# Linear scans of the recurrence over both feature halves at once, and three first products of the expert sum on ScalarE

### Which function is being tuned?

```python
def wkv(w, u, k, v):                      # per sequence, scanned over time
    def step(carry, kv):
        aa, bb, pp = carry
        kk, vv = kv
        ww = u + kk
        p = jnp.maximum(pp, ww)
        e1 = jnp.exp(pp - p)
        e2 = jnp.exp(ww - p)
        y = (e1 * aa + e2 * vv) / (e1 * bb + e2)
        ww2 = pp + w
        p2 = jnp.maximum(ww2, kk)
        e1 = jnp.exp(ww2 - p2)
        e2 = jnp.exp(kk - p2)
        return ((e1 * aa + e2 * vv, e1 * bb + e2, p2), y)
...
# attention: x = x + (sigmoid(r) * wkv(-exp(time_decay), time_first, k, v)) @ Wo.T, of _layernorm(x)
...
logits = jnp.einsum('bsd,ed->bse', x1, router_w) + router_b
top_v, top_i = lax.top_k(logits, TOPK)
top_w = jax.nn.softmax(top_v, axis=-1)
rw = jnp.sum(jax.nn.one_hot(top_i, E, dtype=x1.dtype) * top_w[..., None], axis=-2)
ye = jax.nn.silu(jnp.einsum('bsd,eod->bseo', x1, expert_w) + expert_b)
combined = jnp.einsum('bse,bseo->bso', rw, ye)
moe_out = jnp.einsum('bsd,od->bso', combined, out_w) + out_b
h = _rmsnorm(x1 + moe_out, norm_w)
ff = jax.nn.gelu(jnp.einsum('bsd,hd->bsh', h, ff_down_w) + ff_down_b, approximate=False)
ff = jnp.einsum('bsh,dh->bsd', ff, ff_up_w) + ff_up_b
return h + ff
```

### Which lines change?

The tiles `aa` and `bb` lose the extra column between the two feature halves, and each linear scan runs over both halves in one instruction of 1024 elements. The factor at the first token of the second half is the exponential of a number near -1e38, so it is zero and starts the second half afresh. In the steady pass the scan of `aa` moves behind the copy of the logits and that of `bb` behind the first search for the largest, the statistics of the next sequence's layer norm (`stats_front`) move to where the first scan was, and no scan is left at the two other places. ScalarE writes the first product (`rw[:, t, 0:1]` times expert 0) for the token tiles 1, 2 and 3; tile 0 stays on VectorE. The semaphore `combined` counts 29 sums for a sequence in place of 32, and `comb_begun` counts the three products of ScalarE.

```diff
@@ -124,8 +124,8 @@
         gd = sb("gd", [P, H, T])
         sd = sb("sd", [P, H, T])
         ev = sb("ev", [P, H, T])
-        aa = sb("aa", [P, H, 1 + T])
-        bb = sb("bb", [P, H, 1 + T])
+        aa = sb("aa", [P, 1 + H * T])
+        bb = sb("bb", [P, 1 + H * T])
         num = sb("num", [P, H, T])
         den = sb("den", [P, H, T])
         tr = sb("tr", [P, H, T])
@@ -237,7 +237,8 @@
         tanh_ready = sig("tanh_ready", 1)
         expert_done = sig("expert_done", NT * NG)
         ye_ready = sig("ye_ready", NT * NG)
-        combined = sig("combined", NT * NE)
+        combined = sig("combined", NT * (NE - 1) + 1)
+        comb_begun = sig("comb_begun", NT - 1)
         t3_done = sig("t3_done", NT)
         combt_ready = sig("combt_ready", NT)
         moe_done = sig("moe_done", 2)
@@ -263,6 +264,10 @@
         EARLY_CONST = 5
         BIAS_CONST = 6
         DVE_CONST = BIAS_CONST + 3
+
+        def sums(t, n):
+
+            return t * (NE - 1) + n + 1
 
         def on(seq):
 
@@ -467,7 +472,7 @@
 
                 def turn_combined(seq, t):
 
-                    te.wait_ge(combined.sem, combined.at(seq, NE * (t + 1)))
+                    te.wait_ge(combined.sem, combined.at(seq, sums(t, NE - 1)))
 
 
                     if t < 2:
@@ -762,10 +767,22 @@
                         i = t * NG + grp
                         act.wait_ge(expert_done.sem, expert_done.at(f, i + 1))
 
-                        if combined.rises(f, EPG * (i + 1 - NY)):
-                            act.wait_ge(combined.sem, combined.at(f, EPG * (i + 1 - NY)))
+                        if i >= NY:
+                            old_t, old_grp = (i - NY) // NG, (i - NY) % NG
+                            act.wait_ge(combined.sem, combined.at(f, sums(old_t, EPG * old_grp + EPG - 1)))
+                        elif on(g):
+                            act.wait_ge(combined.sem, combined.at(g))
                         act.activation(ye[:, i % NY, :], pe[:, i % 2, :], ACT.Silu,
                                        scale=1.0 / WSCALE).then_inc(ye_ready.sem, 1)
+
+                def begin_combined(t):
+
+                    act.wait_ge(route.sem, route.at(f))
+                    act.wait_ge(ye_ready.sem, ye_ready.at(f, t * NG + 1))
+                    if on(g):
+                        act.wait_ge(t3_done.sem, t3_done.at(g, t + 1))
+                    act.activation(comb[:, t, :], ye[:, t * NG % NY, 0:C], ACT.Identity,
+                                   scale=rw[:, t, 0:1]).then_inc(comb_begun.sem, 1)
 
                 def copy_combined(seq, t):
                     act.wait_ge(t3_done.sem, t3_done.at(seq, t + 1))
@@ -978,6 +995,7 @@
                         silus(i // NG, (i % NG,))
                         if on(n):
                             normalise_front((i - 2,))
+                    begin_combined(1)
                     silus(1, (2,))
                 if on(n):
                     copy_front()
@@ -991,8 +1009,11 @@
                         fade(0, 1)
                     for i in range(1, NG + 1):
                         silus(2 + i // NG, (i % NG,))
+                        if i == 1:
+                            begin_combined(2)
                         if on(b):
                             normalise_proj((i - 1,))
+                    begin_combined(3)
                     silus(3, (1,))
                 if on(b):
                     copy_proj()
@@ -1034,8 +1055,8 @@
                 v.memset(xt1[:, h, 0:1], 0.0)
                 v.memset(xt2[:, h, 0:2], 0.0)
                 v.memset(pp[:, h, 0:1], NEG_INF)
-                v.memset(aa[:, h, 0:1], 0.0)
-                ins = v.memset(bb[:, h, 0:1], 0.0)
+            v.memset(aa[:, 0:1], 0.0)
+            ins = v.memset(bb[:, 0:1], 0.0)
             ins.then_inc(early_const.sem, 1)
             dve.wait_ge(decay_exp.sem, 1)
             v.tensor_scalar(decay[:], decay[:], -1.0, None, ALU.mult).then_inc(early_const.sem, 1)
@@ -1072,32 +1093,35 @@
                                            op0=ALU.mult, op1=ALU.subtract).then_inc(wel_ready.sem, 1)
 
             def body(g, f, b, a, n):
+                flat = lambda x: x[:].rearrange("p h t -> p (h t)")
+                shifted = lambda x: x[:, 0:H * T].rearrange("p (h t) -> p h t", h=H)
+
                 def wkv_step(i):
                     if i == 0:
                         dve.wait_ge(e2_ready.sem, e2_ready.at(a))
                         dve.wait_ge(v_ready.sem, v_ready.at(a))
                         v.tensor_tensor(ev[:], gd[:], vv[:], ALU.mult).then_inc(wkv.sem, 1)
-                    elif i in (1, 2):
-                        h = i - 1
-                        dve.wait_ge(e1_ready.sem, e1_ready.at(a, h + 1))
+                    elif i == 1:
+
+                        dve.wait_ge(e1_ready.sem, e1_ready.at(a))
                         dve.wait_ge(wkv.sem, wkv.at(a, 1))
-                        v.tensor_tensor_scan(aa[:, h, 1:1 + T], fd[:, h, :], ev[:, h, :], 0.0, ALU.mult,
-                                             ALU.add).then_inc(wkv.sem, 1)
-                    elif i in (3, 4):
-                        h = i - 3
-                        v.tensor_tensor_scan(bb[:, h, 1:1 + T], fd[:, h, :], gd[:, h, :], 0.0, ALU.mult,
-                                             ALU.add).then_inc(wkv.sem, 1)
+                        v.tensor_tensor_scan(aa[:, 1:], flat(fd), flat(ev), 0.0, ALU.mult,
+                                             ALU.add).then_inc(wkv.sem, 2)
+                    elif i == 3:
+
+                        v.tensor_tensor_scan(bb[:, 1:], flat(fd), flat(gd), 0.0, ALU.mult,
+                                             ALU.add).then_inc(wkv.sem, 2)
                     elif i == 5:
 
                         dve.wait_ge(sg_ready.sem, sg_ready.at(a))
                         dve.wait_ge(wkv.sem, wkv.at(a, 5))
                         if on(b):
                             dve.wait_ge(rwkv_ready.sem, rwkv_ready.at(b))
-                        v.scalar_tensor_tensor(out=den[:], in0=bb[:, :, 0:T], scalar=1.0, in1=sd[:],
+                        v.scalar_tensor_tensor(out=den[:], in0=shifted(bb), scalar=1.0, in1=sd[:],
                                                op0=ALU.subtract, op1=ALU.mult).then_inc(wkv.sem, 1)
                     elif i == 6:
 
-                        v.tensor_tensor(num[:], aa[:, :, 0:T], vv[:], ALU.subtract).then_inc(wkv.sem, 1)
+                        v.tensor_tensor(num[:], shifted(aa), vv[:], ALU.subtract).then_inc(wkv.sem, 1)
                     elif i == 7:
                         dve.wait_ge(wkv.sem, wkv.at(a, 7))
                         v.tensor_tensor(num[:], num[:], sd[:], ALU.mult).then_inc(wkv.sem, 1)
@@ -1276,7 +1300,8 @@
                     v.tensor_tensor(xh[:], x2t[:], hh[:], ALU.add).then_inc(xh_ready.sem, 1)
                 if on(a):
                     wkv_step(0)
-                    wkv_step(1)
+                if on(n):
+                    stats_front()
                 if on(f):
                     for h in range(H):
                         dve.wait_ge(s1_ready.sem, s1_ready.at(f, h + 1))
@@ -1287,10 +1312,6 @@
                         if on(g):
                             dve.wait_ge(moe_done.sem, moe_done.at(g))
                         v.tensor_tensor(x1l[:, h, :], x1[:, h, :], x1h[:, h, :], ALU.subtract).then_inc(x1l_ready.sem, 1)
-                if on(n):
-                    stats_front()
-
-
                 if on(f):
                     wide = lambda x: x.unsqueeze(2).to_broadcast([P, NT, NE])
 
@@ -1317,7 +1338,7 @@
                         dve.wait_ge(route.sem, route.at(g))
                     v.tensor_copy(lg[:], pk[:, 0, 0:NT * NE].rearrange("p (t e) -> p t e", e=NE)).then_inc(logits_read.sem, 1)
                 if on(a):
-                    wkv_step(2)
+                    wkv_step(1)
                 if on(f):
                     dve.wait_ge(logits_read.sem, logits_read.at(f))
                     largest(0, lg)
@@ -1342,8 +1363,6 @@
                     dve.wait_ge(picks.sem, picks.at(f, 5))
                     v.scalar_tensor_tensor(out=lg2[:], in0=sel[:, 0], scalar=NEG_INF, in1=lg[:], op0=ALU.mult,
                                            op1=ALU.add).then_inc(picks.sem, 1)
-                if on(a):
-                    wkv_step(4)
                 if on(f):
                     dve.wait_ge(picks.sem, picks.at(f, 6))
                     largest(1, lg2)
@@ -1357,6 +1376,7 @@
                     dve.wait_ge(tanh_ready.sem, tanh_ready.at(f))
                     if on(g):
                         dve.wait_ge(combined.sem, combined.at(g))
+                        dve.wait_ge(comb_begun.sem, comb_begun.at(g))
                     for j, s in ((0, 0.5), (1, -0.5)):
                         v.tensor_scalar(w12[:, j, :], th[:], s, 0.5, ALU.mult, ALU.add).then_inc(route.sem, 1)
                     dve.wait_ge(picks.sem, picks.at(f))
@@ -1374,14 +1394,17 @@
                             for k in range(EPG):
```

(7 more changed lines are left out.)

### What did one profiled run look like?

How to read it: one execution, slowest core, us unless ns; L and a number is a source line. 1 busy time by engine, 2 the same in 40 slices (tenths; PEclk the granted TensorE clock), 3 DMA queues, 4 the chain that set the end, 5 groups by cost and what they waited for, 6 DMA issues and landing times. The chain is left out here.

```text
span 955.0 us, 15810 instructions
## 1 busy us (share of the span) xinstructions
PE 875.7 (92%) x4292; PEld 481.6 (50%) x4292; DVE 854.5 (89%) x1581; ACT 722.0 (76%) x1237; POOL 224.2 (23%) x472
## 2 busy tenths in 40 slices
PE   3557999999999999999999999999999999979896
PEld 1233555555545555554555555555555555445543
DVE  6897999999999999999999999999999999967563
ACT  4748697887878788787878788687978878565554
POOL 3470413131141403113140322214131221111100
PEclk9778999999999999999999999999999999999999
DMA  7110100101020100102010020101001010100000
GB/s 215 45 44 1 45 1 5 63 1 67 0 66 0 36 30 0 66 0 66 0 53 13 0 66 0 66 0 66 0 0 66 1 45 1 45 0 23 1 23 22
DMA packets 28788, 29.66 MB, mean 31 GB/s; under 512 B 2106, under 2 KB 28500, under 8 KB 28500
## 3 DMA queue, kind: packets, MB, share of 16 engines
q1 hardware_dynamic: 28756, 29.27, 9.3%
HBM read 20.87 MB, written 8.39 MB: 31 GB/s over the span
## 5 line engine op out<-in xcount | busy, mean ns | idle before, releaser
L1385 DVE SCALAR_TENSOR_TENSOR comb<-ye,rw,comb 128x256 f32<-128x256 f32 x448 | 216.2, 483 | 19.6 <-ACT ye L767 5.4
L767 ACT ACTIVATE ye<-pe 128x512 f32<-128x512 f32 x256 | 151.2, 596 | 106.4 <-PE pe L465 94.5
L465 PE MATMUL pe<-weh,x1l 128*128 128x512 f16 x512 | 194.0, 379 | 0.0
L464 PE MATMUL pe<-wel,x1h 128*128 128x512 f16 x512 | 194.0, 379 | 0.0
L463 PE MATMUL pe<-weh,x1h 128*128 128x512 f16 x512 | 194.0, 379 | 0.0
L461 PE MATMUL pe<-brow,ones 128*128 128x512 f16 x256 | 97.1, 379 | 18.1 <-ACT ye L767 18.1
L416 POOL TENSOR_TENSOR msv<-ms,rms_eps_c 128x2 f32<-128x2 f32 x32 | 10.9, 342 | 408.5 <-ACT sq L787 408.5
L387 POOL TENSOR_TENSOR mo<-st 128x4 f32<-128x4 f32 x32 | 21.7, 678 | 297.5 <-DVE st L1167 193.8
L465 PEld LDWEIGHTS pe<-weh,x1l 128*128 128x128 f16 x512 | 50.0, 98 | 60.5
L464 PEld LDWEIGHTS pe<-wel,x1h 128*128 128x128 f16 x512 | 50.0, 98 | 60.5
L463 PEld LDWEIGHTS pe<-weh,x1h 128*128 128x128 f16 x512 | 50.1, 98 | 50.4
(11 more groups left out here) (168 smaller groups left out, 1947.4 us busy)
## 6 DMA issues: line engine op xcount, KB each, us to landing
xa<-in_x SPq DMA_DIRECT2D x16, 512.0 KB, 3.6
xres<-in_x SPq DMA_DIRECT2D x16, 512.0 KB, 4.4
out_y<-yo SPq DMA_DIRECT2D x15, 512.0 KB, 2.9
ye<-in_w_expert SPq DMA_DIRECT2D x2, 1024.0 KB, 8.2
wa<-in_w_attn SPq DMA_DIRECT2D x1, 1024.0 KB, 11.7
out_y<-yo SPq DMA_DIRECT2D x2, 256.0 KB, 2.1
wpw<-in_w_pw SPq DMA_DIRECT2D x1, 256.0 KB, 11.7
wout<-in_w_out SPq DMA_DIRECT2D x1, 256.0 KB, 6.9
```

Of the source, the lines that this page charges most:

```text
L464: nc.tensor.matmul(dst, x1h[:, h, tok], wel[:, h, cols], start=False, stop=False)
L465: mm = nc.tensor.matmul(dst, x1l[:, h, tok], weh[:, h, cols], start=False, stop=h == H - 1)
L767: act.activation(ye[:, i % NY, :], pe[:, i % 2, :], ACT.Silu, scale=1.0 / WSCALE).then_inc(ye_ready.sem, 1)
L1385: v.scalar_tensor_tensor(out=comb[:, t, :], in0=src, scalar=rw[:, t, e:e + 1], in1=comb[:, t, :], op0=ALU.mult, op1=ALU.add).then_inc(comb ...
```

### How fast was the old version?

| what | value |
|---|---|
| median of 3 runs | 960.75 us (960.32 to 964.72) |
| profiled execution, its own time | 956.83 us |
| its span | 955.0 us |
| TensorE busy | 875.7 us (92%) |
| VectorE busy | 854.5 us (89%) |
| ScalarE busy | 722.0 us (76%) |
| expert sum on VectorE, first product (L1381) | 64 times, mean 348 ns |
| expert sum on VectorE, the others (L1385) | 448 times, mean 483 ns |
| linear scans of 512 elements (L1084, L1088) | 64 times, mean 1219 and 1213 ns |
| idle time of ScalarE ahead of the SiLU of the experts (L767) | 106.4 us, of it 94.5 us for TensorE |

### What was predicted before the run?

The prediction took TensorE to bound the kernel: a top-two logit gap 0.8 to 0.9 us late, against 0.36 us slack, opens 0.4 to 0.55 us in about 14 sequences, 6 to 7 us, giving 967 us, between 960.5 and 972.

### Faster or slower?

The changed kernel takes 969.88 us against 960.54 us, as medians of four runs each. It is slower by 0.9%, some 9 us. The four runs of the changed kernel lie between 966.40 and 974.90 us, and the profiled one is the lowest of them. It took 966.4 us with a span of 964.6 us, which is 9.6 us more than the span before.

What follows compares the result with a forecast made beforehand.

Steps and rivals of the forecast that it cites:

- That TensorE bounds the kernel, and that VectorE's saved time buys nothing.: In steady state TensorE is busy nearly all the time; VectorE time saved in the expert sum does not shorten ScalarE's chain.
- That ScalarE takes the products in its pauses.: VectorE gives up three products of 0.35 us per sequence; ScalarE takes them while waiting for matmuls, without moving the end.
- How late the gap comes: 0.8 us, perhaps 0.9.: Between router logits and top-two subtraction: 4.4 - 3.4 - 0.2 = 0.8 us later, perhaps 0.1 more from the second search's wait.
- The slack of 0.36 us: Third group's SiLU ends at 435.62, TensorE takes up the fifth group at 436.03: 0.36 us slack after 0.05 handover.
- The sum: a new gap of 0.4 to 0.55 us in 14 sequences, 6 to 7 us.: The delay of 0.8 to 0.9 us leaves TensorE a new gap of 0.4 to 0.55 us, in about 14 sequences.
- That nothing later takes it back.: The 6 to 7 us lost in TensorE's new gaps stay lost, as TensorE is continuously busy.
- Nothing else: 967 us.: Whole kernel: 967 us expected, between 960.5 and 972; chance 0.55 of slower by over 0.5%.
- The way to the other side,: Lighter VectorE pulls ScalarE's chain forward, taking 0.6 us off TensorE's 1.2 us gap in 14 sequences: 953 us; faster 0.12.

### Why was the prediction right?

The main cause: between the copy of the router's logits and the subtraction that makes the gap of the two largest, VectorE now has four half scans' worth of work (two joined scans) where it had three half scans, and the statistics that used to fill its wait ahead of the copy are gone from there. So the gap comes 1.09 us later in every steady pass. ScalarE's queue holds the SiLU of the third expert group behind the tanh of that gap, and TensorE waits for this SiLU ahead of the fifth group. It loses 0.72 us in a pass of 55.06 us. With the joined scans, their new places and the moved statistics alone the kernel took 969.9 us against 959.73 us, and with the products on ScalarE alone 958.86 us. With one scan moved from ahead of the gap to behind the first tile's sum, and all else as changed, it took 961.82 us against 960.99 us and 55.07 us in a pass. With each joined scan cut back into two half scans at its new place it took 968.98 us against 959.73 us and 55.80 us in a pass, so the scans' place and not the length of one instruction makes the loss of each pass.

- **That TensorE bounds the kernel, and that VectorE's saved time buys nothing.** Right. The products on ScalarE alone took 15.5 us from VectorE's busy time and left a steady pass at 55.06 us.
- **That ScalarE takes the products in its pauses.** Right. The product of 0.50 us for the second tile stands where ScalarE had idled 0.42 us for matmuls, the next SiLU starts no later (1.02 us behind the normalisation ahead of it, before and after), and with the products alone TensorE's waits for SiLU stayed at 18.1 us in 15 places.
- **How late the gap comes: 0.8 us, perhaps 0.9.** The mechanism was right, and this term was sized too small: 1.09 us, read from the start of TensorE's product of `xk`, far ahead in the same pass, in both traces (30.66 and 31.75 us to the gap). The stretch from the logits copy to the gap grew by 1.24 us. Of this the scans make 1.04 us, two of 2.21 and 2.22 us for three of 1.13. The forecast had put 1.0 us for that. The copy comes 0.15 us sooner and not 0.2. The rest, some 0.2 us, is small instructions whose waits nothing hides any more: the scan behind the copy starts 0.20 us after it in place of 0.09, and the second search starts 0.21 us behind the instruction that it reads, where 0.10 us passed before the next instruction. The forecast had left 0.1 us for this.
- **The slack of 0.36 us, by which the SiLU of the third group was ready ahead of the fifth group.** Right. This SiLU came 1.07 us later against the start of `xk`'s product and the fifth group 0.71 us, a difference of 0.36 us.
- **The sum: a new gap of 0.4 to 0.55 us in 14 sequences, 6 to 7 us.** The number of sequences was right and the size too small, as it hangs on the gap's lateness. TensorE lost 0.72 us ahead of the fifth group in ten sequences and some 0.27 us in three more (there its weight load waits 0.40 us for SiLU, and the busy time hides the gap). In the first sequence TensorE waited there already, and the wait grew from 0.82 to 1.86 us. Together this is about 9 us.
- **That nothing later takes it back.** This step missed in the profiled executions. The first thirteen distances from one logits copy to the next grew by 8.96 us in all, but the fourteenth (813.11 to 865.96 us before, 823.94 to 875.51 us after) is 1.28 us shorter than before, so from the first copy to the last it is only 7.69 us. The granted clock in this stretch was 0.97 before and 1.00 after. Whether the clock makes up all of the 1.28 us is not shown.
- **Nothing else: 967 us.** Measured 969.88 us, inside the range of 960.5 to 972. Of the 9.6 us between the two profiled spans 1.87 us lie in the ramp, the stretch ahead of the first logits copy in which the pipeline fills, and the forecast had no term for them. They are three parts: a row of small GpSimd instructions started 0.94 us sooner, from there to TensorE's next transposes it took 1.21 us longer beside the joined scans (14.92 us in place of 13.71), and from there to the copy 1.60 us longer, with one product of eight matmuls that took 5.40 us in place of 3.70. The first of the two longer stretches comes from the joining: with half scans in the new places it is 13.71 us again. What makes the product slow was not settled. That the ramp's 1.87 us and the 1.28 us won back late nearly cancel is luck.
- **The way to the other side,** that a lighter VectorE shortens ScalarE's chain and the gap of 1.2 us: it did not happen. That wait is 1.20 to 1.21 us in the steady pass of both kernels and of the five variants.

Behind the late gap stood a second limit, which the forecast had not seen. With the scan moved only to right behind the gap, the kernel took 964.09 us against 959.73 us, and 0.17 us a pass stayed: the scan then delayed the first tile's sum, which TensorE transposes between two expert groups. Pushing it behind that sum as well removed this too (55.07 us).

### What carries over to other kernels?

The slack of a result is the time by which it can come later before the engine at the end of the chain waits. Price a move on an engine off the critical path by the slack of each result that stands behind it in its queue, not by the engine's busy time: 15.8 us less work on VectorE came with 9 us more in total, mainly since one result of 128x4 elements came 1.09 us late in each pass against a slack of 0.36 us. Work that fills an engine's wait for another engine is free there. The statistics (1.31 us) did so for the router's matmuls; moved ahead, they brought the logits copy only 0.15 us sooner and left VectorE idle for 1.08 us, while one more half scan's worth of work (1.04 us) then stood behind the copy. When one consumer's slack is mended, look at the next result in the same queue before moving on, and then push the long instruction behind it as well.

### What did the runs show of the hardware?

**GpSimd's small instructions can last as long as the VectorE scan beside them.** The layer-norm statistics of the ramp are a row of 128x4 instructions on GpSimd. In the timeline of GpSimd of the kernel before, beside scans of 512 elements:

```profile
59.45 1.10 POOL L387 TENSOR_TENSOR mo<-st 128x4 f32<-128x4 f32 x1 [0.58 <-DVE st L1130]
...
60.66 1.16 POOL L389 TENSOR_TENSOR mo<-st 128x4 f32<-128x4 f32 x1
61.77 1.16 POOL L391 TENSOR_TENSOR mo<-mo 128x4 f32<-128x4 f32 x1
62.88 1.16 POOL L393 TENSOR_TENSOR mo<-mo,ln_eps_c 128x4 f32<-128x4 f32 x1
```

And in that of the kernel after, beside joined scans of 1024:

```profile
58.51 1.11 POOL L392 TENSOR_TENSOR mo<-st 128x4 f32<-128x4 f32 x1 [1.66 <-DVE st L1154]
...
59.72 2.25 POOL L394 TENSOR_TENSOR mo<-st 128x4 f32<-128x4 f32 x1
61.92 2.22 POOL L396 TENSOR_TENSOR mo<-mo 128x4 f32<-128x4 f32 x1
64.10 0.20 POOL L398 TENSOR_TENSOR mo<-mo,ln_eps_c 128x4 f32<-128x4 f32 x1
```

Unhindered such an instruction takes 0.20 us. With the half scans in the new places it was 1.16 us again, so the length of the scan sets it. The row of eleven took 9.5 us before (59.45 to 68.98) and 10.7 us after (58.51 to 69.25). The Trainium skill, page "SBUF — State Buffer", section "SBUF: two separate sides", says that VectorE and GpSimd share a port pair which one of them holds for a whole instruction, and that a VectorE instruction with two SBUF inputs takes part in this against a GpSimd instruction that reads SBUF. The traces agree with it, with 1.16 us beside the short scans and 2.25 us beside the long ones.

In the steady pass this costs nothing here: 55.79 us with the joined scans and 55.80 us with half scans at the same places. In the ramp TensorE waits for the end of a chain that starts with this row: its last result releases ScalarE's normalisation (at 69.02 us before and 69.29 us after), and a copy behind that in ScalarE's list releases TensorE. Its next transposes, before and then after:

```profile
73.16 1.94 PE L440 MATMUL pt<-ident,xn 128*128 128x128 f32 x8 [10.11 <-ACT xt L840]
```

```profile
73.43 1.94 PE L445 MATMUL pt<-ident,xn 128*128 128x128 f32 x8 [12.13 <-ACT xt L857]
```

From the start of the row to these it is 13.71 us before (59.45 to 73.16) and 14.92 us after (58.51 to 73.43). It is 13.71 or 13.72 us in all three kernels with half scans and 14.92 us in all four with joined scans, wherever the scans stand in the steady pass.

**A scan costs twice a plain instruction.** A joined scan of 1024 elements needs 2.21 us to the next start, and a product of two tensors of 1024 elements 1.14 us (427.75 to 428.89 in the timeline after). The Trainium skill, page "DVE: opcode table, instruction layouts, handler registers and perf-mode slots", section "6. Datapath and trigger behaviour", says that the scan runs at half throughput, and the trace agrees.

**One product in the ramp is slow in some profiles.** TensorE's timeline, of the kernel before and of the one after:

```profile
87.71 3.70 PE L446 MATMUL pk<-xr,wa 128*128 128x512 f32 x8 [2.40 <-DVE xr L1147]
```

```profile
87.98 5.40 PE L451 MATMUL pk<-xr,wa 128*128 128x512 f32 x8 [2.40 <-DVE xr L1171]
```

The busy times by stretch from 86 to 92 us (TensorE, weight loads, VectorE, ScalarE, GpSimd, granted clock, DMA share, GB/s), of the kernel before and then after:

```profile
86.00:92.00 6.00, 4.29 (x10) 2.01 (x11) 5.90 (x7) 4.54 (x7) 0.00 (x0) 1.00 0.00 0
```

```profile
86.00:92.00 6.00, 4.02 (x6) 1.70 (x7) 6.00 (x9) 4.19 (x6) 0.00 (x0) 0.72 0.00 0
```

The granted clock was 1.00 of 2.4 GHz before and 0.72 on the mean after, so part of this product ran at the lower of the two levels, 1.2 GHz, behind the same wait of 2.40 us. From TensorE's transposes above to the first logits copy it is 26.11 us before and 27.71 us after. The slow product was also in the profile with ScalarE's products alone (5.40 us), which has no joined scan, and not in the one with half scans in the new places (3.70 us). So it isn't tied to the joining. Whether anything in the change brings it about, or each execution draws it anew, stays open: only one execution of each kernel was profiled, and no run was made for it.
